# A causal attention with a mixture of experts: the attention's instruction order drawn up from modelled engine times

**Profiler page.** The page is one execution under the profiler, slowest core; times in us unless marked ns, Lnnn a source line. Parts: engine busy times, 40 slices in busy tenths (PEclk is TensorE's granted clock), DMA queues, the critical chain, the costliest instruction groups (busy, mean ns, idle before and its releaser), DMA issues.

```text
span 1211.9 us, 17142 instructions
## 1 busy us (share of the span) xinstructions
PE 1059.7 (87%) x5520; PEld 591.4 (49%) x5521; DVE 641.6 (53%) x1402; ACT 492.0 (41%) x1136; POOL 514.5 (42%) x470
## 2 busy tenths in 40 slices
PE   8999799999888798899898898799788978888891
PEld 4544355555444343344344344344332347888881
DVE  4123354555456566776776775767455044544444
ACT  5110110111454546445456354645466633444440
POOL 1022022000064766674655574476559923433331
PEclk9999999999898889888899898989889999999886
DMA  9867567766220201010040000000000004211116
GB/s 341 315 216 287 218 203 251 265 218 233 105 57 9 68 18 40 27 49 1 12 146 1 8 13 1 1 14 6 1 1 16 3 23 135 59 53 53 53 40 219
DMA packets 45365, 114.48 MB, mean 94 GB/s; under 512 B 8885, under 2 KB 26333, under 8 KB 36573
## 3 DMA queue, kind: packets, MB, share of 16 engines
q1 hardware_dynamic: 39789, 102.41, 25.3%
q0 software_dynamic: 4352, 9.05, 2.2%
q10 hardware_dynamic: 1152, 2.10, 0.5%
HBM read 90.79 MB, written 14.32 MB: 87 GB/s over the span
## 4 chain that ended last, share of the span: by engine, by line
PE 69%; DVE 9%; issue 5%; ACT 5%; DMA 4%; POOL 4%; SPq 3%; ACTq 0%; POOLq 0%
PE ps L1283 16%; PE ps L1403 11%; PE ps L1360 10%; PE ps L1481 9%; PE ps L1544 6%; PE ps L1379 5%; PE ps L1563 4%; DVE mx L1123 3%; ACT pb L780 2%; POOL pb L673 2%; PE ps L1555 2%; DVE rd L1104 2%; POOL dispatched_rows L680 1%; PE ps L1413 1%; SPq L548 1%
## 5 line engine op out<-in xcount | busy, mean ns | idle before, releaser
L1123 DVE TENSOR_REDUCE mx<-ps 128x1 f32<-128x512 f32 (+3 forms) x576 | 348.0, 639 | 236.6 <-PE ps L1403 181.1
L673 POOL TENSOR_TENSOR pb<-pb 128x512 f32<-128x512 f32 (+2 forms) x280 | 323.7, 1185 | 299.6 <-PE ps L1360 298.2
L780 ACT ACTIVATE pb<-ps 128x512 f32<-128x512 f32 (+2 forms) x576 | 286.1, 564 | 291.7 <-PE ps L1481 219.9
L1403 PE MATMUL ps<-kst,qst 96*128 96x512 f32 (+3 forms) x576 | 277.7, 515 | 29.3 <-DVE mx L1123 24.2
L1283 PE MATMUL ps<-ring,xn 128*128 128x512 f32 x512 | 254.8, 607 | 9.5 <-DMA ring<-adj_t 5.7
L1481 PE MATMUL ps<-qst,kst 97*128 97x512 f32 (+2 forms) x576 | 223.5, 443 | 28.4 <-ACT pb L780 24.9
L1403 PEld LDWEIGHTS ps<-kst,qst 96*128 96x128 f32 x576 | 107.8, 198 | 172.5 <-issue 125.0
L1481 PEld LDWEIGHTS ps<-qst,kst 97*128 97x128 f32 x576 | 111.9, 202 | 105.3 <-ACT pb L780 77.0
L1360 PE MATMUL ps<-pb,v 128*32 128x512 f32 (+3 forms) x1152 | 156.2, 617 | 0.0
L1283 PEld LDWEIGHTS ps<-ring,xn 128*128 128x128 f32 x512 | 92.3, 194 | 75.2 <-issue 65.0
L688 POOL DMA_INDIRECT result_rows<-od,pb x72 | 70.3, 977 | 115.3 <-DVE od L1237 112.9
(11 more groups left out here) (173 smaller groups left out, 993.1 us busy)
## 6 DMA issues: line engine op xcount, KB each, us to landing
ring<-adj_t SPq DMA_DIRECT2D x64, 1024.0 KB, 5.2
qst<-hl SPq DMA_DIRECT2D x96, 64.0 KB, 2.0
pb<-dispatched_rows SPq DMA_DIRECT2D x72, 66.0 KB, 1.8
kst<-result_rows SPq DMA_DIRECT2D x8, 512.0 KB, 7.5
kst<-hl SPq DMA_DIRECT2D x48, 64.0 KB, 2.0
w<-w_t SPq DMA_DIRECT2D x1, 2728.0 KB, 10.7
cs<-cos_t SPq DMA_DIRECT2D x8, 256.0 KB, 3.7
cs<-sin_t SPq DMA_DIRECT2D x8, 256.0 KB, 4.5
```

The source lines that it names most:

```text
L673: nc.gpsimd.tensor_tensor(pb[:, even % PB, h, lo:CH], pb[:, even % PB, h, lo:CH], pb[:, odd % PB, h, lo:CH], ALU.add).then_inc(s_add, 1)
L780: nc.scalar.activation(pb[:, sn % PB, h, lo:CH], ps[:, n % SB, lo:CH], ACT.Exp, scale=SCALE).then_inc(s_exp, 1)
L1123: nc.vector.reduce_max(mx[:, TPC * h + t, k:k + 1], bank[:, 0:w], X_AXIS).then_inc(free(o), 1)
L1403: last = nc.tensor.matmul(bank[:, 0:w], qst[0:STACK, c % QS, h, P * t:P * t + P], kst[0:STACK, h // 2, CH * k:CH * k + w], start=True, sto ...
```

**Old kernel.**

| | before |
|---|---|
| time of the profiled execution | 1213.95 us |
| span in the trace | 1211.9 us |
| TensorE busy | 1059.7 us, 87% |
| VectorE busy | 641.6 us, 53% |
| ScalarE busy | 492.0 us, 41% |
| GpSimd busy | 514.5 us, 42% |
| mean granted TensorE clock | 0.933 |
| attention, from 346 us to the end of the last values at 972 us | 626 us |

**Reference program.**

```python
def block(x):                                   # (4096, 128)
    f = layernorm(x)
    h = adj @ (f @ neigh_W.T) / (adj.sum(1, keepdims=True) + 1.0)
    x = x + concat([f, h]) @ lin_W.T            # graph layer
    u = layernorm(x)
    h = rmsnorm(u, ln1_w)
    q, k, v = rope(h @ wq.T), rope(h @ wk.T), h @ wv.T
    att = softmax(causal(q @ k.T / sqrt(32)))   # four heads
    u = u + (att @ v) @ wo.T
    flat = rmsnorm(u, ln2_w)
    probs = softmax(flat @ router_w.T)
    p, e = top_k(probs, 2)
    p = p / (p.sum(-1, keepdims=True) + 1e-9)
    out = sum over the two experts of p * ((silu(flat @ w1[e].T) * (flat @ w3[e].T)) @ w2[e].T)
    return x + u + out
```

**Patch.** ORDER is now drawn up by running through the steps with a clock of each engine (PE, ACT, DVE, POOL): every operation placed adds a modelled time to its engine, and an item, a step of a chain or a product for the maxima is placed where the model has its inputs ready and its engine not too far ahead. A step's values product stands between the third and the fourth score of the next step. A pair becomes direct where the modelled GpSimd is over 2.7 us behind TensorE, beside the two fixed ones. For all chunks but the last, the denominators are no longer inverted as four 128x128 pieces: DMA turns one row of each head into a 128x16 tile, one reciprocal runs on that, and DMAs take it through DRAM back to 128x512. The chain is cut into single steps: squares by tile with the sum accumulated, the copy apart from the exponential, and the routing in twelve steps, two fewer, since the ranks are taken of the unscaled exponentials and the sum enters at the 1e-9 term.

```diff
-QUOTA = {0: 14, 1: 13, 2: 40, 3: 62, 4: 87, 5: 113}
-PROJ_AT = 0.8
-SPREAD = {0: 0.9, 7: 0.9}
-FIRST_AT = {1: 4.5}
-AFTER_AT = {"r0": 2.2, "r1": 2.5, "r2": 2.8, "r3": 3.1, "yd": 3.4, "wo": 3.8, "sq": 4.2, "sum": 4.8, "fa": 5.0,
-            "fn": 5.6, "ft": 6.2, "rt": 6.6, "rx": 7.0, "rs": 7.4, "rf": 8.4, "cu": 8.8}
-CONSUMER = {"wo": "wa", "ft": "fy", "rt": "rl", "cu": "cs"}
-AFTER_STRETCH = {1: 1.0, 2: 1.1}
-SCORE_COST, MASK_COST, VALUES_COST, DEN_COST = 0.24, 0.12, 1.0, 0.45
+LAST_PAIRS = {0: (0,), 7: (15,)}
+CONSUMER = {"wa": "wo", "fy": "ft", "rl": "rt", "cs": "cu"}
+ROUTE_STEPS = 12
+PE_US = {"score": 0.24, "mask": 0.1, "max": 0.26, "values": 0.88, "den": 0.86, "wo": 0.6, "ft": 0.45, "rt": 0.5, "cu": 0.3,
+         "qa": 0.86, "qb": 0.86, "kk": 0.86, "v": 0.7, "mt": 0.16, "na": 0.6, "nb": 0.6, "hrow": 0.45}
+DVE_US = {"max": 0.66, "mt": 0.3, "mr": 0.3, "qa": 0.7, "qb": 0.7, "kk": 1.4, "na": 1.6, "nb": 1.6, "n1": 2.6, "n3": 0.6,
+          "r": 0.95, "rc": 0.3, "yd": 1.5, "wa": 0.7, "fr": 0.2, "rl": 1.2, "ro": 0.5, "cs": 1.5,
+          "weights": 2.3}
+ACT_US = {"exp": 0.48, "v": 0.5, "evacuate": 0.6, "evden": 0.6, "sq": 0.45, "fa": 1.6, "fn": 0.42, "table": 1.3, "fy": 0.7,
+          "rx": 0.3, "cp": 0.63, "n2": 2.2, "n4": 0.42, "hrow": 0.7}
+POOL_US = {"add": 1.2, "split": 3.2, "dispatch": 1.0}
+HOP, GATHER, SPREAD_OUT = 0.2, 2.6, 5.0
+POOL_LATE, MAX_LEAD, CHAIN_LEAD, STACKED = 2.7, 1.5, 1.8, 8.0
 
...
-DIRECT = {0: (0,), 7: (15,)}
-DISPATCHES = {2: 2, 3: 2}
...
+        def after(c):
+
+            divide = DIVIDE if c == NCH - 1 else ("rc", "yd")
+            each = range(TPC)
+            return ([(k, c) for k in divide + ("wo", "wa")] + [("sq", c, t) for t in each]
+                    + [("fa", c), ("fr", c)] + [("fn", c, t) for t in each]
+                    + [(k, c) for k in ("ft", "fy", "rt", "rl", "rx", "cp")] + [("ro", c, n) for n in range(ROUTE_STEPS)]
+                    + [("cu", c), ("cs", c)] + [("dispatch", c, n) for n in range(2 * TPC)])
 
...
+        def emit(o):
+
+            ORDER.append(o)
+            kind = o[0]
+            if kind == "score":
+                _, sn, h = o
+                c = chunk_of(sn)
+                part = (CH - first_column(sn)) / CH
+                t = spend("PE", PE_US["score"] * max(part, 0.5) + PE_US["mask"] * (part < 1 or sn == steps_before(c + 1) - TPC),
+                        end.get(("exp", NH * sn + h - SB), 0.0))
+                if loaded[0] != "exp":
+                    loaded[0] = "exp"
+                    spend("ACT", ACT_US["table"])
+                t = max(t + HOP, end.get(("den", (sn - PB) // 2), 0.0) if sn >= PB else 0.0)
+                end["exp", NH * sn + h] = spend("ACT", ACT_US["exp"] * max(part, 0.4), t)
+            elif kind == "values":
+                part = (CH - first_column(o[1])) / CH
+                end[o] = spend("PE", PE_US["values"] * part, end["exp", NH * o[1] + 3])
+            elif kind == "add":
+                part = (CH - first_column(2 * o[1] + 1)) / CH
+                end[o[0], o[1]] = spend("POOL", POOL_US["add"] * part, max(end["exp", 2 * NH * o[1] + NH + o[2]],
+                                                                          end["values", 2 * o[1]]))
+            elif kind == "den":
+                ready = end["exp", 2 * NH * o[1] + 7] if o[1] in direct else end["add", o[1]]
+                part = (CH - first_column(2 * o[1])) / CH
+                end[o] = spend("PE", PE_US["den"] * part * (1 + (o[1] in direct)), ready)
...
+        def before(o):
+
+            return end.get(previous.get(o), 0.0) + {"rc": GATHER, "yd": SPREAD_OUT if o[1] < NCH - 1 else HOP}.get(o[0], HOP)
+
+        ON_DVE = ("wa", "rl", "ro", "n1")
+        ON_ACT = ("sq", "fa", "fn", "rx", "cp", "n2", "n4", "fy", "v")
+
+        def may(o):
+
+            kind, now = o[0], busy["PE"]
+            if kind == "dispatch":
+                return end["cs", o[1]] + HOP <= now and busy["POOL"] <= now + 0.6
+            if kind == "wo" and o[1] and ("cs", o[1] - 1) not in end:
+                return False
+            if kind in PE_US:
+                if kind == "mt" and end["mr", o[1]] + HOP > now:
+                    return False
+                return bank_free(len(read)) <= now and (kind in ("max", "mt") or before(o) <= now)
+            if kind in CONSUMER and end[CONSUMER[kind], o[1]] + HOP > now:
+                return False
+            if kind == "yd" and o[1] and ("rt", o[1] - 1) not in end:
+                return False
+            last = (previous.get(o) or o)[0]
+            if before(o) > now + 0.1 and not (last in ON_DVE and kind in DVE_US) and not (last == kind and kind in ON_ACT):
+                return False
+            if kind == "fn" and o[1] and end.get(("dispatch", o[1] - 1, 2 * TPC - 1), float("inf")) > now:
+                return False
+            if kind in ON_ACT:
+                return busy["ACT"] <= now + 0.5
+            return busy["DVE"] <= now + CHAIN_LEAD
+
+        def may_max(o):
+
+            if busy["DVE"] > busy["PE"] + MAX_LEAD:
+                return False
+            if o[0] == "weights":
+                return ready_weights[0]
+            if o[0] == "mr":
+                return True
+            if o[0] == "max" and o[1] >= 4 and end.get(("kk", o[1]), float("inf")) + STACKED > busy["PE"]:
+                return False
+            return may(o)
+
...
+        def fill():
+
+            placed = True
+            limit = 2
+            while placed:
+                placed = False
+                while dens and end.get(("add", dens[0]), 0.0 if dens[0] in direct else float("inf")) <= busy["PE"]:
+                    add_den(dens.pop(0))
+                for chain in chains:
+                    if chain and may(chain[0]):
+                        emit(chain.pop(0))
+                        placed = True
+                if queue and limit and may_max(queue[0]):
+                    limit -= 1
+                    emit(queue.pop(0))
+                    placed = True
+
+        def add_den(m):
+            emit(("den", m))
+            if m + 1 in {steps_before(c + 1) // 2 for c in range(NCH - 1)}:
+                c = chunk_of(2 * m)
+                emit(("evden", c))
+                start_chain(after(c), ("evden", c))
+
...
+            ready_weights[0] = c == NCH - 1
+            if c == 0:
+                start_chain([("na", NCH - 1), ("nb", NCH - 1)] + [(k, NCH - 1) for k in NORM[:3]]
+                            + [("n4", NCH - 1, t) for t in range(2 * TPC)] + [("hrow", NCH - 1)])
             for key in range(n_keys):
                 sn = steps_before(c) + key
+                if key == 1 and 1 <= c and c + 3 < NCH:
+                    start_chain(project(c + 3))
+                while dens and 2 * dens[0] + PB <= sn:
+                    add_den(dens.pop(0))
                 for h in range(NH):
+                    if h == 3 and sn:
+                        emit(("values", sn - 1))
+                        if key == 0:
+                            emit(("evacuate", c - 1))
+                        fill()
+                    emit(("score", sn, h))
+                    fill()
+                if sn % 2:
+                    m = sn // 2
+                    if m not in direct and busy["POOL"] > busy["PE"] + POOL_LATE:
+                        direct.add(m)
+                    if m not in direct:
+                        for h in range(NH):
+                            emit(("add", m, h))
+                    dens.append(m)
+            while ("mt", c + 1) in queue:
+                emit(queue.pop(0))
+        for it in queue:
+            emit(it)
+        emit(("values", N_STEPS - 1))
+        emit(("evacuate", NCH - 1))
+        while dens:
+            add_den(dens.pop(0))
+        emit(("evden", NCH - 1))
+        for chain in chains:
+            for o in chain:
+                emit(o)
+        start_chain(after(NCH - 1), ("evden", NCH - 1))
+        for o in chains.pop():
+            emit(o)
...
+            def denominators_turned(c):
+
+                sp.wait_ge(s_dv, c + 1)
+                for h in range(NH):
+                    sp.dma_start(dn[HD * h:HD * h + HD, :], rd[HD * h:HD * h + 1, :].rearrange("a (j q) -> a j q", j=HD)
+                                 ).then_inc(s_gat, 16)
+                sp.wait_ge(s_gi, c + 1)
+                sp.dma_start(inv_rows.rearrange("h (j q) -> (h j) q", j=HD), dn[:, :]).then_inc(s_inr, 16)
+                sp.wait_ge(s_inr, 16 * (c + 1))
+                for h in range(NH):
+                    sp.dma_start(rd[HD * h:HD * h + HD, :], inv_rows[h:h + 1, :].broadcast_to([HD, CH])).then_inc(s_rd, 16)
+
...
             for c in range(1, NCH):
+                if c + 3 < NCH:
+                    tables(c + 3)
+                if c > 1:
+                    denominators_turned(c - 1)
                 if c == 1:
                     await_read(sp, ("nb", NCH - 1))
```

(126 more changed lines are left out.)

28 lines of the change are left out of this document (16 added, 12 removed).

**Forecast.** TensorE was taken to bound the attention, so only its waits could be won. The terms 20 + 12 + 14 + 5 + 5 - 4 + 2 summed to 54 us saved, giving 1158 us, range 1122 to 1196.

**Outcome.** Faster: a run takes 2.8% less time than it did.

The changed kernel takes 1178.47 us (four runs, 1173.95 to 1185.23) against 1212.76 us before: the ratio is 0.9722, with a 95% interval of 0.9674 to 0.9769, so it is faster by 34.3 us. The profiled execution took 1177.82 us.

A forecast was written before the change was run, and what follows sets the result against it.

The forecast's parts named there:

- TensorE sets the pace: In the attention, about 346 to 972 us, TensorE is busy 85 to 89 us of every 100; other engines have slack.
- waits before the chain's items: TensorE's waits before output projection and routing counts: chain steps placed only with input ready, so 20 of 27 us go.
- waits for maxima: TensorE's waits for maxima read by VectorE, 24.0 us: holding the maxima to VectorE's pace removes 12 us.
- VectorE's lighter load: VectorE loses four reciprocals a chunk, 25.5 us over seven chunks; given beside the 12 us off waits for maxima.
- off the path: The DMA turn of the denominators was claimed to be only latency in mid-chunk, delaying nothing; no size given.
- the last chunk's 14 us: Last chunk: values ahead of the fourth score cover the wait for the first bank's exponential, 1 us for each of 14 pairs.
- the 5.0 us of GpSimd's additions: Last chunk: GpSimd's four additions were taken to bound a pair of steps at 5.0 us, against 6.2 us then.
- 5 us of the same wait elsewhere: Outside the last chunk's pairs, the same wait for an exponential was to shrink by 5 us.
- The small terms: Clock gain of perhaps 5 us, cost of 4 us for direct pairs, and 2 us saved at the end by shorter routing.
- a higher granted clock with fewer stalls: Granted clock was 0.86 to 0.93 in chunks with stalls; fewer stalls were to give perhaps 5 us.
- the 5 and the 4 us: Perhaps 5 us gained from the granted clock, and 4 us allowed for pairs sent straight to TensorE at about 0.86 us each.
- the first two terms: 20 us from waits before output projection and routing counts, and 12 us from waits for maxima.

**Why the prediction was right or wrong.**

The change was forecast to save 54 us, to 1158 us with a range of 1122 to 1196; it saved 34.3 us, to 1178.47 us. In what follows the chain is what comes behind each chunk of queries: division, output projection, normalisation, routing. A step is one key tile of a chunk: four score products of TensorE, four exponentials of ScalarE, one product with the values.

**The main cause.** The new order took 34.3 us of idle time from TensorE: in the attention it was busy 575.05 us before and 574.35 us after, and idle 85.0 and 50.7 us. With the new order and VectorE's four reciprocals a chunk put back, the kernel took 1178.48 us, as much as the changed kernel (1178.47 us); with the old order and only the shorter chain it took 1218.14 us, 1.0032 of the kernel before. So the order carries the gain (with four pairs of steps more that it sends past GpSimd's additions, which weren't tried alone), and the DMA turn of the denominators (one reciprocal on a 128x16 tile that DMAs fill and empty) doesn't. The shorter chain brought nothing in the old order; the new order with the longer chain wasn't run.

**Right: TensorE sets the pace, and its waits are what there was to win.** Its idle time in the attention fell by 34.3 us where the span fell by 35.9 us and the median time by 34.3 us.

**Right in kind, too low in size: waits before the chain's items.** I expected 20 us of TensorE's waits before the output projection and the routing counts to go; 24.9 us went. Of the waits for maxima I expected 12 us; they fell from 24.2 to 8.1 us, by 16.1. That these waits were worth their full length was read from the trace alone; letting the order place the two items up to 1.5 us earlier left the time at 1178.05 us and the waits nearly as small, so it put no price on them.

**Wrong reason within it: VectorE's lighter load.** I gave the removed reciprocals, 25.5 us of VectorE, as a reason for the shorter waits for maxima. Back on VectorE in the new order they cost no time, and TensorE's waits for maxima were then shorter still, 2.0 us. In the old order the DMA turn, with the shorter chain, made the kernel slower (1237.44 us): VectorE waited 42.9 us for the gathering DMA, and TensorE's idle time in the attention rose by 10.4 us. Its busy time rose by 15.6 us, at a granted clock of 0.90 against 0.92; what lowered the clock there isn't shown. So the turn was off the path in the new order, as the prediction had it, and on it in the old.

**Wrong: the last chunk's 14 us.** I said that with a step's values product ahead of the next step's fourth score the wait for the first score bank's exponential is covered, and that a pair of steps would fall from 6.2 us towards the 5.0 us of GpSimd's additions. The pair stayed at 6.2 us. As idle time of TensorE there was less to win than 14 us, too: its waits for probabilities in the last chunk were 9.1 us before the change, and 7.1 us after. Between two values products stand four scores on three banks, so one of the four waits for the exponential three scores back, wherever the values stand; moving them only changes which. With the values put back behind the fourth score the kernel took 1180.75 us, the same within the spread. With the values in two halves, two scores between each, TensorE's waits for probabilities before a score fell from 20.4 to 5.6 us in the whole attention, the exponential left the chain and the pair took 5.8 us. That also shows that 5.0 us was no bound to sum by: with each two scores at 0.66 us, values at 0.99 and denominators at 0.86, TensorE alone needs about 5.5 us (4 x 0.66 + 2 x 0.99 + 0.86), an estimate from those rows. The last chunk as a whole, from one evacuation of the values to the next, still fell from 112.7 us (859.64 to 972.32) to 102.7 (834.17 to 936.89), since a wait of 4.8 us before the output projection stood in it and is gone, with shorter ones beside it. Behind that wait the granted clock had been 0.55 (875 to 880 us).

The Trainium skill, in Perfetto Trace Analysis, section Optimization Strategy, says that the same gap repeating on the engine that should be saturated can mean too few buffers. This trace agrees: a gap of 0.28 us before one score recurs in step after step of the last chunk, and it went when only two scores stood between two values products. The same page of the Trainium skill, section Identifying the Most-Contended Engine, warns that TensorE's busy share is no good measure of the room that is left, as matmuls are pipelined. The trace points the same way: the two gaps of a pair are 0.56 us of idle time, but covering them took 0.4 us from the pair even with 0.3 us of added values (4 x 0.57 - 2 x 0.99), so they were worth some 0.7 us.

**Wrong: 5 us of the same wait elsewhere.** The waits for probabilities fell from 24.9 to 20.4 us in the whole attention, last chunk and all, so these two terms of 19 us together brought 4.5. As summed, they took away 19 of the 21.6 us of such waits that the prediction had listed, nearly all.

**Missed: what holding back the maxima costs.** In the new order the score products for a chunk's maxima are held to VectorE's pace. Those that aren't placed by the end of a chunk are put there in one go, and the first score of the next chunk then waits for the DMA of their row: 13.2 us in three waits where it was 2.1. With a new wait of 4.3 us for a key stack that is 15.4 us given back. The price is higher than these waits, as the granted clock falls at them. In the last of the three TensorE was busy 0.38 us from 826 to 830.5 us; from 834 to 838 us the granted clock was 0.50, the lower of its two levels (1.2 GHz), and four scores with a values product took 4.13 us (834.04 to 838.17). In the same chunk at 1.00 a step with its wait took 2.68 us (900.40 to 903.08). Behind the other two waits the clock was 0.50 as well (586 to 594 and 706.8 to 714 us). No run took these waits away, so what an earlier row would bring is not measured.

**The small terms.** I expected 5 us from a higher granted clock with fewer stalls; over the attention it went only from 0.92 to 0.93, and behind the three waits for the maxima's row it was 0.50. The stretch I had taken for one without stalls isn't one: from 900 to 950 us before the change TensorE was busy 43.42 of 50 us at a clock of 1.00, no more than where the clock was 0.86 to 0.93 (85 to 89 of 100). Its waits there were of 0.28 us, and two of 1.0 to 1.1 us; the stretches at 0.50 and 0.55 named above lie behind waits of 4.0 to 4.8 us. Four pairs of steps more skip GpSimd's additions and go straight to TensorE (the denominators take 624 products and not 592, and each such pair adds eight), at 0.86 us each. TensorE's busy time came out 0.7 us lower, so the clock and these pairs about cancel, as the 5 and the 4 us did in the sum. The end, behind the attention, was given 2 us for the shorter routing and brought 0.9 (239.9 to 239.0 us).

The sum as measured, in the order of the terms above (waits before the chain's items, for maxima, for probabilities, for the row's DMA, for the key stack): 24.9 + 16.1 + 4.5 - 11.1 - 4.3 = 30.1 us, and 0.7 us of busy time, 0.9 us at the end and some 4 us of small waits make up the 35.9 us of the span. The forecast of 54 us was too large by the 14.5 us of the waits for probabilities and the 15.4 us given back, less the 9 us by which the first two terms were too small and the 4 us of small waits that it left out. So the time came out inside the range partly because errors of both signs stood in the sum.

**What to carry to other kernels.**

When several in-order engines share one list of work, placing each item where a simple clock of every engine has its input ready can win the waits at the joints (24.9 us of them here), and cutting work from an engine that isn't the bottleneck can win nothing (26.3 us of reciprocals: 0 us). The repeated wait in this loop came of three buffers against four items between two long operations, so moving the long operation around the loop didn't help. Splitting it took the wait away and cost more than the wait; a fourth buffer wasn't tried. Items held back for pace have a deadline: check what waits behind the last of them, and what the clock does after that wait.

**What the runs showed that was not expected.**

The halves of a values product took 0.57 us each against 0.99 us for the whole, so splitting added 0.15 us to a step of full width in the last chunk. Over the whole attention it added 27.5 us to the values products (178.35 us against 150.82), more than 0.15 us for each of the 144 steps would be (21.6 us), while TensorE's idle time fell by 13.4 us. The kernel with the split took 1198.41 us, some 20 us more than the changed one. The old order with the DMA turn lost 23.7 us (1237.44 against 1213.77 us for the kernel before on the same chip), though it takes work from VectorE: a DMA chain of short transfers in the place of reciprocals of 0.93 us needs its latency planned for. Only some 10 us of that loss is idle time of TensorE; the rest is busy time at a lower granted clock.
